# A graph kernel's last stage: a first wave of 12 groups, the last but one group finished before the last, node ids loaded first

### What is the reference?

```python
h = jnp.maximum(_layernorm(x, axis=-1), 0.0)
xw = jnp.matmul(h, w)                                      # layer 0
agg = segment_sum(edge_weight[:, None] * xw[src], dst, num_segments=N_NODES)
x = x + jax.nn.relu(agg + b)
h = jnp.maximum(_layernorm(x, axis=-1), 0.0)
tmp = jnp.concatenate([h[dst], h[src], edge_attr], axis=1) # layer 1
msg = jax.nn.relu(tmp @ W1 + b1) @ W2 + b2
return x + segment_sum(msg, dst, num_segments=N_NODES)
```

### What does the change do?

The first wave of stage three has 12 groups in place of 8. In the turn of the last group (48), VectorE, ScalarE and TensorE do what is left of group 47 before they begin group 48. The node ids are loaded before the bias.

```diff
-AHEAD1, AHEAD3 = 14, 8
+AHEAD1, AHEAD3 = 14, 12
...
+            sp.dma_start(ids_all[:, :, :, :].rearrange("p g k t -> p (g k t)"), ids).then_inc(ids_loaded, 16)
             sp.dma_start(b_sb[:, :], b.partition_broadcast(P)).then_inc(bias_loaded, 16)
-            sp.dma_start(ids_all[:, :, :, :].rearrange("p g k t -> p (g k t)"), ids).then_inc(ids_loaded, 16)
...
                 seq = 2 * NG + g
+                if g == NG - 1:
+                    message(g - 1)
                 wait_gathered(seq)
...
                 normal(seq, cat[:, tiles_of(g), to_dst], rstd[:, :]).then_inc(cat_ready, 1)
-                if g:
+                if 0 < g < NG - 1:
                     message(g - 1)
...
                 seq = 2 * NG + g
+                if g == NG - 1:
+                    sums(NG + g - 1, ps_sum2)
+                    totals(NG + g - 1)
                 square(seq)
                 root(seq)
...
-                if g:
+                if 0 < g < NG - 1:
                     sums(NG + g - 1, ps_sum2)
...
-                if g:
+                if 0 < g < NG - 1:
                     totals(NG + g - 1)
...
             for g in range(NG):
+                if g == NG - 1:
+                    message_sums(g - 1)
+                    totals(g - 1)
                 pe.wait_ge(cat_ready, g + 1)
...
-                if g:
+                if 0 < g < NG - 1:
                     message_sums(g - 1)
...
-                if g:
+                if 0 < g < NG - 1:
                     totals(g - 1)
```

### Where does the old version spend its time?

One profiled execution on the slowest core, in us unless ns is written; L12 is line 12 of the kernel. 1 busy time (PEld: TensorE's weight loads), 2 busy tenths in 40 slices (PEclk: granted clock), 3 DMA queues, 4 the chain that ended last, 5 costly groups with the idle time before them and its releaser, 6 DMA issues.

```text
span 1514.0 us, 9050 instructions
## 1 busy us (share of the span) xinstructions
PE 831.1 (55%) x2254; PEld 311.1 (21%) x2254; DVE 674.7 (45%) x1870; ACT 272.8 (18%) x674; POOL 1183.2 (78%) x984
## 2 busy tenths in 40 slices
PE   4777764655454654100000058988868687675783
PEld 1222221211111211000000023333323233232231
DVE  6677744354434354155555544444323233233321
ACT  1111111101001101022223212222212122121210
POOL 6788888888888888677777777888888888888774
PEclk9999877767666767555555558888777677777777
DMA  9722222222222222489999811222222222222221
GB/s 352 227 24 23 23 20 21 19 21 21 18 20 21 18 21 18 123 321 363 347 345 354 315 21 17 16 16 16 16 16 16 16 15 16 16 16 16 15 14 9
DMA packets 122764, 125.04 MB, mean 83 GB/s; under 512 B 94695, under 2 KB 104743, under 8 KB 122712
## 3 DMA queue, kind: packets, MB, share of 16 engines
q0 software_dynamic: 75264, 24.15, 19.1%
q1 hardware_dynamic: 47448, 100.31, 18.3%
HBM read 56.75 MB, written 67.63 MB: 82 GB/s over the span
## 4 chain that ended last, share of the span: by engine, by line
POOL 52%; DMA 16%; issue 15%; PE 10%; DVE 3%; ACT 2%; POOLq 0%; SPq 0%; DVEq 0%
POOL agg L202 16%; POOL cat L186 12%; POOL out_rows L202 12%; POOL agg_src L186 11%; DMA agg<-work,row_all 8%; PE bank L446 6%; DMA out_rows<-work,row_all 6%; PE bank L440 1%; DVE work L293 1%; PE bank L495 1%; PE bank L487 1%; DMA cat<-x,ids_all 1%; DMA agg_src<-agg,ids_all 1%; ACT hidT L424 1%; DVE var L281 0%
## 5 line engine op out<-in xcount | busy, mean ns | idle before, releaser
L446 PE MATMUL bank<-work,wh 128*48 128x512 f32 x392 | 258.3, 822 | 255.3 <-DVE wh L288 255.3
L202 POOL DMA_INDIRECT out_rows<-work,row_all x196 | 307.5, 1569 | 74.2 <-issue 57.3
L202 POOL DMA_INDIRECT agg<-work,row_all x196 | 307.2, 1568 | 63.8 <-issue 59.2
L293 DVE TENSOR_SCALAR work<-bank,dst_col 128x512 f32<-128x512 f32 x392 | 266.6, 743 | 77.7 <-PE bank L446 77.7
L275 DVE TENSOR_REDUCE total<-cat 128x4 f32<-128x192 f32 x98 | 34.3, 350 | 503.1 <-DMA cat<-x,ids_all 273.5
L440 PE MATMUL bank<-lines,ident 49*128 49x512 f32 x196 | 113.9, 664 | 257.0 <-DVE work L321 248.8
L446 PE MATMUL bank<-work,msg 128*48 128x512 f32 x392 | 252.0, 802 | 0.4 <-DVE msg L347 0.4
L186 POOL DMA_INDIRECT cat<-in_x,ids_all x196 | 191.7, 978 | 63.8 <-issue 48.2
L186 POOL DMA_INDIRECT cat<-x,ids_all x196 | 190.5, 972 | 59.7 <-issue 46.9
L186 POOL DMA_INDIRECT agg_src<-agg,ids_all x196 | 186.0, 949 | 61.2 <-issue 59.1
L379 ACT ACTIVATE sumT<-bank 48x512 f32<-48x512 f32 x98 | 57.9, 591 | 523.9 <-PE bank L446 523.9
(11 more groups left out here) (42 smaller groups left out, 625.6 us busy)
## 6 DMA issues: line engine op xcount, KB each, us to landing
agg<-bias_rows SPq DMA_DIRECT2D x28, 672.0 KB, 12.9
work<-in_x SPq DMA_DIRECT2D x28, 672.0 KB, 7.4
work<-agg SPq DMA_DIRECT2D x28, 672.0 KB, 9.0
x<-work SPq DMA_DIRECT2D x28, 672.0 KB, 4.0
out_rows<-work SPq DMA_DIRECT2D x28, 672.0 KB, 5.5
cat<-in_x,ids_all POOLq DMA_INDIRECT x196, 2.5
cat<-in_ea SPq DMA_DIRECT2D x49, 64.0 KB, 2.1
agg<-work,row_all POOLq DMA_INDIRECT x196, 3.1
```

The lines of the kernel that those rows point to most:

```text
L202: pool.indirect_dma_start(to, bass.IndirectOffsetOnAxis(ap=row_all[:, i:i + 1], axis=0), tot_all[:, i, :], None, compute_op=ALU.add).then_ ...
L293: last = nc.vector.tensor_scalar(same[:, g % 2, t, :], ps_dst[g % 2][:, :], dst_col[:, g * GT + t:g * GT + t + 1], None, ALU.is_equal)
L446: last = nc.tensor.matmul(bank[0:D, :], left[:, g % 2, t, :], same[:, g % 2, t, :], start=t == 0, stop=t == GT - 1)
```

### What were the times without the change?

| | |
|---|---|
| median of 3 runs | 1516.58 us (1514.45 to 1517.34) |
| profiled execution, its own time / its span | 1516.1 us / 1514.0 us |
| GpSimd (POOL) busy | 1183.2 us (78%) |
| TensorE (PE) busy | 831.1 us (55%) |
| VectorE (DVE) busy | 674.7 us (45%) |
| ScalarE (ACT) busy | 272.8 us (18%) |
| adds into the output, L202, x196 | 307.5 us busy, 74.2 us idle before them, 57.3 of it "issue" |
| gathers of x1, L186, x196 | 190.5 us busy, 59.7 us idle before them, 46.9 of it "issue" |

### Did it help?

The kernel needs nearly the same time, 0.46% less.

The changed kernel takes 1509.26 us (median of 5 runs, 1509.25 to 1510.19); the kernel before takes 1517.01 us in five runs beside them. The ratio is 0.9954, 95% interval 0.9939 to 0.9968, which is 7.0 us of 1517. The profiled execution took 1509.25 us, its span is 1507.1 us, against 1516.1 and 1514.0 before.

What follows compares the result with a forecast made beforehand. The prediction took GpSimd's queue to bound the kernel from the third stage on. It summed 3 us (reordered end), 1 (larger wave) and 0.4 (ids) to some 4.4 us, giving 1512.2 us, range 1508.5 to 1515.5.

Steps and rivals of the forecast that it cites:

- the mechanism at the end: GpSimd's queue: group 47's total no longer waits for group 48's gather, normalization and transposes; group 48's chain becomes the limit.
- the larger wave: GpSimd's queue, stage three: sixteen gathers move ahead of the first add, shortening early waits for totals; 1 us, no more.
- the ids: Loading ids first advances the first gather, which waited 4.35 us for them, by about 0.4 us, carried through the queue.
- The reordered end: Last group's turn: 7.37 us wait before group 47's add falls to about 2.33; last add starts 3 us earlier.
- Group 48's own total: End of group 48's chain: stays near 1495.5, so the last add starts near 1496 rather than 1499.07.
- The forecast's two terms: Group 48's chain: loses 4.88 us of group 47's sums, but its square begins some 4.8 us later; they nearly cancel.
- The strongest way to a slower kernel: ScalarE's new order: late group 47 sums hold group 48's square longer than 4.88 us; about 1519 us; slower 0.08.
- The returning wait: GpSimd's adds, larger wave: part of a removed wait for a total comes back at the next group.

### Why was the prediction right, and which terms were off?

The forecast was 1512.2 us, 4.4 us faster, range 1508.5 to 1515.5; measured were 1509.26 us, 7.0 us faster by the ratio (0.9954, interval 0.9939 to 0.9968). The direction and the mechanism at the end held; the sum was short because of the larger wave, and perhaps of the ids. 1.7 us of the gain came from a place that the forecast did not count, which brought the time near the lower end of the range.

**Main cause: two parts of about equal size.** The kernel before with only the new order in the last group's turn takes 1512.98 us against 1516.12 (ratio 0.9978, interval 0.9969 to 0.9988; 3.3 us). The kernel before with only the wave of 12 takes 1513.74 us (ratio 0.9978, interval 0.9968 to 0.9988; 3.3 us). Only the node ids first gives 1516.07 us (ratio 0.9994, interval 0.9985 to 1.0003; 0.9 us, not told apart from nothing). Neither "the new end is the cause" nor "the larger wave is" stands alone.

**The reordered end, forecast 3 us: right.** The step was that the wait for group 47's total shrinks to the landing of the adds before it, and that group 48's own total then sets the last add. Group 47's total no longer stands behind group 48's gather, so the wait of 7.37 us in front of its add fell to 2.27 us, ended by the landing of group 46's adds; 2.33 had been forecast. From the last gather to group 48's first add it took 22.26 us instead of 25.26, 3.00 less. In the Trainium skill, the page "DMA: Bandwidth & Descriptors", section "Rules for kernel authors", says that an accumulating DMA has to wait for the semaphore of an earlier one that touches the same bytes, or an update is lost. The kernel's wait for that landing is of this kind; it cost 2.27 us here, and no run took it away.

**Group 48's own total, forecast to stay in place: right as a sum.** It came 21.72 us after the last gather began before the change (1495.53 less 1473.81) and 21.65 after it (1493.24 less 1471.59). On the trace's own time it came 2.3 us earlier, at 1493.24, nearly all because the last gather began 2.2 us earlier. The forecast's two terms were 4.88 us of sums out of the chain and a square held back 4.8 us. The first was about right: from the start of the transposes to the start of the first layer's matmul it took 5.85 us before (1481.43 to 1487.28) and 1.34 after (1481.08 to 1482.42), 4.5 less. The second was not. The square was ready to run at about 1475.3, when its input was written (1474.97 plus 0.36), and began at 1479.35, some 4.0 us late. But VectorE worked 2.72 us of comparisons meanwhile, so only 1.76 us of that hold reached the variance. Nearly all the rest went to slower matmuls, at a lower clock of TensorE, which the forecast had not counted: the last chain's matmuls at lines 503 and 509 and the final sums took 1.47, 1.94 and 5.03 us, where the same three had taken 1.12, 1.09 and 3.63 before, 2.6 us more in all. That the two errors cancelled is luck. The strongest way to a slower kernel, a square held longer than the chain gains, did not come about, because group 47's sums were done at 1477.95 (1474.32 plus 3.63) and did not run late. The rows of before for this reading are the last gather, the transposes, the matmuls of the two layers and the final sums:

```profile
1473.81 0.94 POOL L186 DMA_INDIRECT cat<-x,ids_all  x1 [0.30 <-issue]
...
1481.43 1.12 PE L487 MATMUL bank<-ident,cat 128*128 128x128 f32 x4 [5.82 <-DVE cat L288]
...
1487.28 1.12 PE L495 MATMUL bank<-catT,w_sb 128*128 128x512 f32 x2
...
1489.19 1.09 PE L501 MATMUL bank<-w_sb,hidT 128*128 128x48 f32 x8 [0.40 <-ACT hidT L424]
...
1490.73 3.63 PE L446 MATMUL bank<-work,msg 128*48 128x512 f32 x8 [0.45 <-DVE msg L347]
```

**The larger wave, forecast 1 us: too small, the term that failed.** The step was that group 43's gathers move up by a whole block of adds and those of groups 44 to 48 by at most one place, so that part of a removed wait comes back at the next group. By the kernel's formula group 44's last gather moves up by a whole block too, from in front of group 42's adds to in front of group 41's. The returning wait was there even so: with the wave of 12 alone the waits in front of the adds of groups 42 and 43 were gone, and the one in front of group 44's had grown from 1.11 to 1.83 us. First to last gather took 597.3 to 597.6 us in the three runs with the plan of 12 at the end of the stage (the order of gathers and adds that a wave of 12 gives), and 598.3 to 599.4 in the three with the plan of 8, about 1.5 us by their means, where 1 was forecast. Missing was a second effect: the close, the time from the end of the last add to the end of the span, was 7.78 to 7.86 us in the three traces with the plan of 8 and 6.15 to 6.19 in the three with the plan of 12, about 1.65 us that the forecast did not hold. It is not the size of the first wave that does this. With a wave of 8 and the plan of 12 taken up from group 24 on, the kernel takes 1510.04 us, with 597.34 us from first to last gather and a close of 6.19 us. Why the order of gathers and adds goes with the length of the close stays open. It is not the landing of the last add, which came about 1.6 us behind that add's end both before the change and after it. Nor does the close fall in equal steps or keep to two values: it was 6.50 us with a wave of 10 and 6.22 with 14.

**The ids, forecast 0.4 us: too small at the source, open at the end.** The first gather began 1.27 us earlier (3.54 against 4.81 us), not 0.4. Stage three began at 873.47 to 874.49 us in the five traces with the ids first and at 874.53 to 875.53 in the three with the bias first, 1.0 us apart by their means. The measured times put it at 0.9 us with an interval that holds zero and the forecast 0.4 alike, so how much of it reaches the end is not shown.

### What carries over to other kernels?

In a software pipeline, the last turn deserves an order of its own: what is left of the last but one item should not stand behind the last one's load, and what it saves is read from the distance between the last load and the last store. When a queue is hardly ever idle, ask of a larger first wave how it changes the order at the end of the stage, not how early the stage begins. Put the time behind the last counted instruction into the account of before and after; here it held 1.7 of 6.9 us.

### What did the runs show of the hardware?

The close of GpSimd's queue is not a fixed cost. Its closing drain took 13.23 us before, 14.61 with the new end alone and 11.60 with the wave of 12 alone, starting at 1500.5, 1495.4 and 1499.6; counted from the end of the last add, the close kept to 7.8 us with the order of a first wave of 8 groups and to 6.2 with that of 12. The last add landed 1.5 to 1.8 us after its end in all eight traces, so the difference lies behind the landing.

TensorE's clock fell inside the last chain. The windows of both kernels, busy time of each engine and then the granted clock, where 1.00 is 2.4 GHz and 0.50 is 1.2 GHz; before (first) and after (second):

```profile
1478.00:1482.00 4.00, 0.57 (x3) 0.58 (x4) 3.24 (x8) 0.30 (x1) 3.39 (x3) 0.52 0.28 12
1482.00:1487.00 5.00, 5.00 (x11) 1.28 (x9) 0.00 (x0) 0.60 (x1) 0.26 (x1) 0.70 0.12 8
1487.00:1493.00 6.00, 5.15 (x21) 2.33 (x21) 0.36 (x1) 1.50 (x3) 3.07 (x2) 1.00 0.10 4
```

```profile
1478.00:1482.00 4.00, 1.10 (x8) 0.74 (x8) 0.89 (x3) 1.69 (x5) 2.18 (x2) 1.00 0.27 12
1482.00:1487.00 5.00, 3.41 (x10) 2.08 (x10) 0.36 (x1) 1.05 (x2) 3.63 (x3) 0.61 0.18 10
1487.00:1493.00 6.00, 5.27 (x12) 1.46 (x12) 0.00 (x0) 0.59 (x1) 2.56 (x2) 0.76 0.24 11
```

Before, 5 us of unbroken matmuls, those of group 47's sums among them, stood between the fall (0.52) and the end of group 48's chain, and it ended at 1.00. After, TensorE had been busy 1.10 of 4 us while the total and the square went through ScalarE, the clock went to 0.61, and the chain that now sets the end ran part of its matmuls below full clock (0.61, then 0.76), which goes with the 2.6 us counted above. In the Trainium skill, the page "TensorE: Matmul & The Clock Gate", section "What's actually happening", says that a gate lowers the array's clock to 1.2 GHz when the engine has been idle and raises it to 2.4 GHz when it has been busy. The traces agree, with 0.52 in a stretch in which TensorE was busy 0.57 of 4 us, 0.61 behind one with 1.10 of 4 us, and 1.00 behind the 5 us of unbroken matmuls.
